# Four heads' row maxima leave PSUM in one copy and a transfer, and a group's maxima run two steps sooner

## The chip, the cores and the metric

The kernel runs on one core of a Trainium2 chip. The metric is the device time of one execution in microseconds (us); of three timed runs of the kernel before, the median is 1063.91 us (1063.22 to 1066.99). Engines are called by their short names: PE (TensorE, matmuls), DVE (VectorE), ACT (ScalarE), POOL (GpSimd), SP (SyncE, which issues transfers). A semaphore is a counter on which one engine waits for another.

## The reference, cut to what matters

One transformer layer on x of 2048 tokens by 512 channels: a layer norm with modulation, causal attention with 16 heads of 32 channels, a gated residual, a second modulated norm, and a feed-forward with 4-bit weights. The change is in the attention:

```python
qkv = x @ w_qkv + b_qkv
q, k, v = jnp.split(qkv, 3, axis=-1)
q, k, v = (heads(q), heads(k), heads(v))
attn = jnp.einsum('bhqd,bhkd->bhqk', q, k) * scale
attn = jnp.where(causal, attn, -jnp.inf)
attn = jax.nn.softmax(attn, axis=-1)
y = jnp.einsum('bhqk,bhkd->bhqd', attn, v)
y = y.transpose(0, 2, 1, 3).reshape(batch, seq_len, channels)
return y @ w_out + b_out
```

A softmax needs each query's maximum over its keys before any exponential. The kernel computes the scores twice: once to find the maxima, once to exponentiate.

## The kernel before, in words

**Stages.** Projections (to about 182 us of the span), attention (182 to 695 us), feed-forward (to the end). Each engine has its own list of instructions, in the order in which the code writes them; semaphores join them.

**Attention.** The 16 heads form four groups g of four heads (HG = 4); the 2048 queries form four chunks c of 512. A step is (g, c, k): for the four heads, 512 queries against one tile of 128 keys. Chunk c has 4(c+1) steps, so a group has 4 + 8 + 12 + 16 = 40 and there are 160 in all, numbered 0 to 159 in the list ROUND; START[g, c] is the number of a chunk's first step (START[1, 3] is 64). On a chunk's last four steps the causal mask cuts the tile, and only 512, 384, 256 and 128 columns are computed. In every step PE writes four tiles of scores into three PSUM banks used in turn (`sc_ps`, BR = 3), ACT takes the exponential of each (128x512, L757) into `prob`, and two steps later PE multiplies `prob` by the values (L1428, into `y_ps`) and by ones (L1440, into `sum_ps`). A bank can be written again once its reader is done: `readers` holds for each bank the semaphore and the count (the helper `wait_free`).

**Maxima.** Between these PE computes a second set of scores, one unit at a time: 128 queries of one head against up to 512 keys, in one of three banks `mx_ps` (L1355). DVE reduces each unit (L1020, or L1016 with the mask). PLAN[at] says which units run in step `at`: four in most steps, five or six in the first 21. When a chunk's last unit is in, DVE folds its partial maxima (L1027) and scales them to 16 bits (L1030, tile `max16`).

**The row.** The maxima must then get from one value per partition into a row: q_st, the stack of transposed queries, has a 97th partition (ROWM = 96) that holds the maxima, and k_st has a constant there, so that the scores matmul subtracts them. PE turns them with 16 small matmuls (L1388) into four rows of one `sc_ps` bank, at partitions 0, 32, 64 and 96; ACT copies these four one by one to partition 96 of q_st (L746, `rows` of ACT). ROWS_AT[at] says in which step: always one after a chunk's last unit. The ACT copies stand behind the four exponentials of that step and ahead of the next step's, and PE's bank waits for all four (`rows_read`). PE also waits for them before a chunk's first scores. The first chunk's row, (0, 0), is made during the projections; the other 15 at steps 0, 9, 21, 26, 34, 46, 62, 66, 74, 86, 102, 106, 114, 126 and 142.

**Other work in the same steps.** ACT copies `y_ps` and `sum_ps` out (L768, L772) in a chunk's second step, behind that step's exponentials; PE waits for it before the next chunk's first values product. ACT's queue also issues the loads of the next group's q, k and v (L872, L867), every second step from 6 to 18 of a group. SP folds the sums through memory; DVE inverts them (L1036) in the fifth step after a chunk's end, and multiplies y (L1042) in the eighth. DVE also decodes packed weights in some steps (L995, L1000), and POOL unpacks them.

## Time and profile before

| what | value |
|---|---|
| median of three timed runs | 1063.91 us (1063.22 to 1066.99) |
| profiled execution, its own time | 1059.48 us |
| its span | 1057.7 us |
| mean granted PE clock | 0.995 |
| busy share of the span: PE, DVE, ACT, POOL | 93%, 76%, 52%, 28% |
| attention (182.18 to 695.20 us of the span) | 513 us, 160 steps |

The span runs from the first instruction to the last; the profiled execution's own time is 1.8 us longer than it. Busy time of PE is modelled at the ends of matmuls, so it is read with the lengths of steps beside it. An idle time in brackets names what ended it.

### The profile page before, as it was taken

What the parts mean: (1) busy time and instruction counts of PE and PEld (TensorE: products, weight loads), DVE (VectorE), ACT (ScalarE), POOL (GpSimd) and SP (SyncE); (2) the same over time, 40 slices, a digit from 0 to 9 for tenths busy, and PEclk for the clock granted to TensorE, in tenths of its full rate; (3) what the DMA queues carried; (4) which work ended last, traced back from release to release, by engine and by line L of the source; (5) the groups of instructions that cost most, each with busy time, mean ns of one, the idle gap of its engine ahead of it and who ended that gap; (6) DMA issues with size and microseconds to landing.
All of it is one profiled execution on the core that took longest, in us unless ns stands there. A gap on an engine that the chain in (4) does not pass through costs nothing.

```text
span 1057.7 us, 24772 instructions
## 1 busy us (share of the span) xinstructions
PE 980.6 (93%) x10064; PEld 535.9 (51%) x10064; DVE 808.1 (76%) x1665; ACT 552.9 (52%) x1054; POOL 298.5 (28%) x310
## 2 busy tenths in 40 slices
PE   2999999899999999999999999988999989999996
PEld 1877776344444443444444354434555545655554
DVE  5887776797889888899887783257887797788675
ACT  3412212566767677666766677562444344254543
POOL 1000000110542221354322431025235245335444
PEclk9999999999999999999999999999999999999999
DMA  8454423532322521156212120050010011001002
GB/s 313 164 180 149 152 99 110 98 103 81 95 67 71 146 90 53 37 135 164 80 49 73 43 73 13 11 215 26 1 51 1 0 60 60 1 1 41 1 1 80
DMA packets 54167, 84.24 MB, mean 80 GB/s; under 512 B 9443, under 2 KB 29923, under 8 KB 53923
## 3 DMA queue, kind: packets, MB, share of 16 engines
q1 hardware_dynamic: 36370, 43.18, 12.5%
q10 hardware_dynamic: 12386, 19.42, 6.6%
q0 software_dynamic: 5296, 20.06, 6.3%
q8 instruction: 79, 1.29, 0.5%
q14 instruction: 36, 0.29, 0.1%
HBM read 58.52 MB, written 24.12 MB: 78 GB/s over the span
## 4 chain that ended last, share of the span: by engine, by line
PE 74%; DVE 10%; ACT 7%; issue 6%; DMA 3%; POOL 0%; SPq 0%; DVEq 0%; ACTq 0%; POOLq 0%
PE mx_ps L1355 9%; PE y_ps L1428 9%; PE sc_ps L1405 9%; PE sum_ps L1440 9%; PE qk_ps L1574 8%; PE d_ps L1490 5%; PE v_ps L1574 4%; PE d_ps L1491 4%; PE f_ps L1458 4%; DVE gu L1107 3%; ACT q_st L746 3%; PE acc_ps L1511 3%; PE acc_ps L1510 3%; PE acc_ps L1509 3%; ACT prob L757 3%
## 5 line engine op out<-in xcount | busy, mean ns | idle before, releaser
L757 ACT ACTIVATE prob<-sc_ps 128x512 f32<-128x512 f32 (+3 forms) x640 | 305.4, 534 | 171.7 <-PE sc_ps L1405 169.4
L1020 DVE TENSOR_REDUCE max_part<-mx_ps 128x1 f32<-128x512 f32 x384 | 255.1, 687 | 41.7 <-PE mx_ps L1355 38.4
L1355 PE MATMUL mx_ps<-k_st,q_st 96*32 96x512 f16 (+3 forms) x2560 | 229.7, 350 | 7.9 <-DVE max_part L1020 4.9
L1107 DVE SCALAR_TENSOR_TENSOR gu<-d_ps,sc,gu 128x512 f32<-128x512 f32 x264 | 190.8, 746 | 56.8 <-PE d_ps L1491 55.8
L1405 PE MATMUL sc_ps<-q_st,k_st 97*32 97x512 f16 (+3 forms) x2560 | 181.3, 348 | 9.4 <-ACT q_st L746 6.8
L1428 PE MATMUL y_ps<-prob,v_g 128*32 128x512 f32 (+3 forms) x1280 | 148.4, 531 | 1.7 <-ACT y L768 1.5
L1440 PE MATMUL sum_ps<-prob,ones 128*32 128x512 f32 (+3 forms) x1280 | 147.5, 528 | 1.1 <-issue 1.1
L788 ACT ACTIVATE gu<-a_ps,sc 128x512 f32<-128x512 f32 x88 | 60.4, 686 | 159.7 <-PE a_ps L1491 140.8
L1016 DVE CUSTOM_DVE_ANT_0 masked_out<-mx_ps,causal 128x128 f32<-128x128 f32 (+3 forms) x256 | 122.0, 486 | 26.6 <-PE mx_ps L1355 25.5
L1355 PEld LDWEIGHTS mx_ps<-k_st,q_st 96*32 96x32 f16 x2560 | 73.6, 95 | 121.9 <-DVE max_part L1020 39.1
L1405 PEld LDWEIGHTS sc_ps<-q_st,k_st 97*32 97x32 f16 x2560 | 74.6, 97 | 119.2 <-issue 44.4
L1490 PE MATMUL d_ps<-h_hi_c,w_gu 128*128 128x512 f16 x264 | 102.8, 389 | 18.4 <-DVE gu L1107 18.0
L1509 PE MATMUL acc_ps<-w_dn,h_hi 128*128 128x512 f32 x176 | 100.5, 571 | 0.4 <-POOL h_lo L646 0.4
L1491 PE MATMUL d_ps<-h_lo_c,w_gu 128*128 128x512 f16 x264 | 100.7, 382 | 0.0
L703 POOL TENSOR_SCALAR_AFFINE_SELECT prob<-prob 128x512 f32<-128x512 f32 x64 | 41.1, 643 | 187.0 <-ACT prob L757 187.0
L646 POOL TENSOR_TENSOR h_lo<-h,h_hi 128x512 fp32r<-128x512 f32 x43 | 55.2, 1284 | 110.2 <-ACT h_hi L803 110.2
L640 POOL TENSOR_TENSOR h<-h,gu 128x512 f32<-128x512 f32 x43 | 56.5, 1315 | 86.6 <-DVE gu L1107 54.9
L933 ACT ACTIVATE qf<-qk_ps,bias_qk 128x512 f32<-128x512 f32 x32 | 22.0, 687 | 99.3 <-PE qk_ps L1574 98.3
L1490 PEld LDWEIGHTS d_ps<-h_hi_c,w_gu 128*128 128x128 f16 x264 | 25.5, 96 | 88.7 <-DVE gu L1107 43.5
L1511 PE MATMUL acc_ps<-w_dn,h_lo 128*128 128x512 f32 x176 | 69.5, 395 | 0.0
L1510 PE MATMUL acc_ps<-w_dn_lo_sb,h_hi 128*128 128x512 f32 x176 | 69.2, 393 | 0.0
L1574 PE MATMUL qk_ps<-h_hi_a,w_hi 128*128 128x512 f32 x128 | 53.3, 416 | 4.7 <-DVE h_lo_a L1210 4.7
(148 smaller groups left out, 1375.4 us busy)
## 6 DMA issues: line engine op xcount, KB each, us to landing
packed<-in_packed POOLq DMA_DIRECT2D x24, 352.0 KB, 4.2
qk_parts<-qs SPq DMA_DIRECT2D x32, 256.0 KB, 2.2
mod_w<-in_wmod ACTq DMA_DIRECT2D x6, 1024.0 KB, 6.7
k_st<-qk_parts ACTq DMA_DIRECT2D x9, 512.0 KB, 4.7
q_st<-qk_parts ACTq DMA_DIRECT2D x9, 512.0 KB, 4.8
v_rows<-vf SPq DMA_DIRECT2D x16, 256.0 KB, 2.0
recip<-recip_row SPq DMA_DIRECT2D x16, 256.0 KB
y_cols<-y POOLq DMA_DIRECT2D x16, 256.0 KB, 2.6
```

What stands on the lines that cost most here:

```text
L757: nc.scalar.activation(prob[:, at % PR, j, lo(c, k):C], sc_ps[entry[0] % BR][:, lo(c, k):C], ACT.Exp).then_inc(prob_ready, 1)
L1016: nc.vector.tensor_tensor_reduce(masked_out[n % 2][:, 0:w], mx_ps[n % XR][:, 0:w], causal[:, C - w:C], 1.0, MASKED, ALU.add, ALU.max, max_ ...
L1020: nc.vector.reduce_max(max_part[:, t * HG + j, b:b + 1], mx_ps[n % XR][:, 0:w], X)\
L1107: nc.vector.scalar_tensor_tensor(out=gu[:, n % 2, s, :], in0=d_ps[m % DB][:, :], scalar=sc_gu[:, s * IT + n % IT, k:k + 1], in1=gu[:, n % ...
L1355: last = nc.tensor.matmul(mx_ps[bank][strip, 0:w], q_st[s][0:ROWM, j, q0 + m * HD:q0 + (m + 1) * HD], k_st[s][0:ROWM, j, b * C:b * C + w], ...
L1405: last = nc.tensor.matmul(bank[strip, a:C], k_st[s][0:ROWM + 1, j, k * P + m * HD:k * P + (m + 1) * HD], q_st[s][0:ROWM + 1, j, c * C + a: ...
L1428: nc.tensor.matmul(y_ps[j * HD:(j + 1) * HD, a:C], v_g[g % 2][:, k, j * HD:(j + 1) * HD], prob[:, at % PR, j, a:C], start=(k == 0), stop=( ...
L1440: last = nc.tensor.matmul(sum_ps[j * HD:(j + 1) * HD, a:C], ones[:, :], prob[:, at % PR, j, a:C], start=(k == 0), stop=(k == STEPS[c] - 1) ...
L1490: nc.tensor.matmul(out[:, :], w_gu[:, k, cols], h_hi[i % 2][:, k, :], start=True, stop=False)
L1491: nc.tensor.matmul(out[:, :], w_gu[:, k, cols], h_lo[i % 2][:, k, :], start=False, stop=True)\
L1509: nc.tensor.matmul(acc_ps[r][:, :], h1_hi[:, n % HB, toks], w_dn[:, t, :], start=(t == 0), stop=False)
L1574: last = nc.tensor.matmul(out[:, :], stat, mov, start=(f == 0 and m == 0), stop=(f == KT - 1 and m == 2))
```

## The change

The four copies of a row become one copy of partitions 0 to 96 of the bank (97x512, which takes along whatever stands between the four rows) into a new SBUF tile `row_stage`; ACT waits until its own copy has landed, and then issues a transfer that takes partitions 0, 32, 64 and 96 of it to the 97th partition of q_st. PE's bank is free after the copy (`rows_copied`); the scores of the chunk wait for the transfer (`rows_landed`). Before a copy ACT waits for the previous row's transfer, since `row_stage` is one tile. The first row, (0, 0), keeps four copies (the rest of the bank is unset then) and gets the transfer too; it waits for `mod_done`, since `row_stage` lies in a tile of the projections.

The plan ends each group's maxima sooner: group 0's in 20 steps instead of 21, the later ones' 40 steps each begin and end two steps earlier. The rows now come at steps 0, 8, 20, 24, 32, 44, 60, 64, 72, 84, 100, 104, 112, 124 and 140.

```diff
-        first, end = (0, START[0, 3] - 3) if g == 0 else (START[g - 1, 3] - 2, START[g, 3] - 2)
+        first, end = (0, START[0, 3] - 4) if g == 0 else (START[g - 1, 3] - 4, START[g, 3] - 4)
...
-        rows_read = sem("rows_read")
+        rows_copied = sem("rows_copied")
+        rows_landed = sem("rows_landed")
+        row_stage = sb("row_stage", 151552, [P, C], F16)
...
             def rows(g, c):
 
+                n = ROW_ORDER.index((g, c))
+                if n == 0:
+                    act.wait_ge(mod_done, 6)
+                else:
+                    act.wait_ge(rows_landed, 16 * n)
                 act.wait_ge(sc_ready, entry[0] + 1)
-                for j in range(HG):
-                    nc.scalar.copy(q_st[g % 2][ROWM:ROWM + 1, j, c * C:(c + 1) * C],
-                                   sc_ps[entry[0] % BR][j * HD:j * HD + 1, :]).then_inc(rows_read, 1)
+                for j in range(HG) if n == 0 else (0,):
+                    used = slice(j * HD, j * HD + 1 if n == 0 else P - HD + 1)
+                    nc.scalar.copy(row_stage[used, :], sc_ps[entry[0] % BR][used, :]).then_inc(rows_copied, 1)
+                act.wait_ge(rows_copied, n + HG)
+                act.dma_start(q_st[g % 2][ROWM:ROWM + 1, :, c * C:(c + 1) * C],
+                              row_stage[0:P:HD, :]).then_inc(rows_landed, 16)
                 entry[0] += 1
...
-                readers.append((rows_read, HG * copies[0]))
+                readers.append((rows_copied, copies[0] + HG - 1))
...
-                        pe.wait_ge(rows_read, HG * (ROW_ORDER.index((g, c)) + 1))
+                        pe.wait_ge(rows_landed, 16 * (ROW_ORDER.index((g, c)) + 1))
```

ACT's queue before, steps 60 to 66: the first CAST is the row of chunk (1, 3), in step 62; the second that of (2, 0), in step 66, behind the two copies of y and sums.

```order
L757 ACTIVATE prob<-sc_ps 128x512 x8
L757 ACTIVATE prob<-sc_ps 128x384 x4
L757 ACTIVATE prob<-sc_ps 128x256 x4
L746 CAST q_st_49<-sc_ps 1x512 x4
L757 ACTIVATE prob<-sc_ps 128x128 x4
L757 ACTIVATE prob<-sc_ps 128x512 x8
L768 COPY y<-y_ps 128x512
L772 COPY sums_sb<-sum_ps 128x512
L757 ACTIVATE prob<-sc_ps 128x512 x4
L746 CAST q_st_50<-sc_ps 1x512 x4
```

The same stretch of ACT's queue now (line numbers are ten higher from here on; L754 is the copy and L756 its transfer).

```order
L767 ACTIVATE prob<-sc_ps 128x512 x8
L754 CAST row_stage<-sc_ps 97x512
L756 DMA q_st_49<-row_stage 1x4x512
L767 ACTIVATE prob<-sc_ps 128x384 x4
L767 ACTIVATE prob<-sc_ps 128x256 x4
L767 ACTIVATE prob<-sc_ps 128x128 x4
L767 ACTIVATE prob<-sc_ps 128x512 x4
L754 CAST row_stage<-sc_ps 97x512
L756 DMA q_st_50<-row_stage 1x4x512
L767 ACTIVATE prob<-sc_ps 128x512 x4
L778 COPY y<-y_ps 128x512
L782 COPY sums_sb<-sum_ps 128x512
```

The row of (1, 3) has moved from the step before a chunk's end to a step of full width; that of (2, 0) from behind the copies of y and sums to ahead of them, into the chunk's first step.

DVE's queue before, steps 59 to 61: the multiplication of y (of chunk (1, 1)), and ten rows later the fold of the maxima of (1, 3).

```order
L1042 TENSOR_TENSOR y<-y,recip 128x512
L1020 TENSOR_REDUCE max_part<-mx_ps 128x1 x2
L1016 ISA masked_out_60,max_part<-mx_ps,causal 128x512
L1016 ISA max_part 128x1
L1020 TENSOR_REDUCE max_part<-mx_ps 128x1 x3
L1016 ISA masked_out_60,max_part<-mx_ps,causal 128x512
L1016 ISA max_part 128x1
L1020 TENSOR_REDUCE max_part<-mx_ps 128x1 x3
L1016 ISA masked_out_60,max_part<-mx_ps,causal 128x512
L1016 ISA max_part 128x1
L1027 TENSOR_REDUCE row_max<-max_part 128x16
```

The same place of DVE's queue now.

```order
L1052 TENSOR_TENSOR y<-y,recip 128x512
L1030 TENSOR_REDUCE max_part<-mx_ps 128x1 x2
L1026 ISA masked_out_60,max_part<-mx_ps,causal 128x512
L1026 ISA max_part 128x1
L1037 TENSOR_REDUCE row_max<-max_part 128x16
L1040 TENSOR_SCALAR max_73<-row_max 128x16
```

The multiplication of y stays in its step; the fold of the maxima has moved up to four rows behind it.

## Rows read from the trace of the kernel before

**Rows 1.** The page's chain of work that ended last, by engine
```profile
PE 74%; DVE 10%; ACT 7%; issue 6%; DMA 3%; POOL 0%; SPq 0%; DVEq 0%; ACTq 0%; POOLq 0%
```

**Rows 2.** Windows: from:to, length, then busy us (instructions) of each engine
```profile
374.63:378.09 3.46, 3.46 (x53) 1.78 (x48) 3.17 (x6) 2.17 (x4) 1.99 (x3) 1.00 1.09 326
...
215.79:222.85 7.06, 6.84 (x125) 2.96 (x120) 5.68 (x13) 5.25 (x12) 1.55 (x3) 1.00 0.39 112
256.73:263.17 6.44, 5.60 (x100) 2.41 (x96) 2.59 (x11) 5.26 (x12) 1.20 (x3) 1.00 0.01 3
269.79:277.69 7.90, 7.28 (x117) 2.82 (x112) 6.49 (x20) 7.73 (x15) 4.67 (x5) 1.00 0.42 118
297.90:305.76 7.86, 7.27 (x118) 2.96 (x113) 6.37 (x14) 6.54 (x12) 5.69 (x6) 1.00 0.31 88
333.01:340.71 7.70, 7.21 (x117) 2.75 (x112) 7.63 (x16) 7.33 (x14) 2.73 (x3) 1.00 0.73 191
384.80:390.71 5.91, 5.00 (x117) 2.66 (x113) 3.29 (x18) 4.51 (x12) 1.30 (x3) 1.00 0.01 4
458.23:466.51 8.28, 7.21 (x116) 2.65 (x112) 8.21 (x15) 7.49 (x14) 6.13 (x7) 1.00 0.83 205
587.88:595.89 8.01, 7.53 (x116) 2.89 (x112) 7.47 (x15) 7.68 (x15) 3.38 (x4) 1.00 0.14 49
639.91:645.47 5.56, 4.46 (x84) 1.85 (x80) 3.59 (x8) 4.51 (x12) 1.23 (x3) 1.00 0.01 3
```

**Rows 3.** The row copies' line: ns min/median/max; who waited for it (us, times)
```profile
L746 ACT CAST q_st<-sc_ps x64: 572/576/578, 161.8 to 643.8; 1x512 f16<-1x512 f32 x64
...
  PEld sc_ps L1405: 14.4, 14
  PE sc_ps L1405: 6.8, 10
```

**Rows 4.** ACT's timeline, steps 64 and 65: start, length, instruction, [idle before it <-releaser]
```profile
391.15 4.57 ACT L757 ACTIVATE prob<-sc_ps 128x512 f32<-128x512 f32 x8 [0.81 <-PE sc_ps L1405]
395.60 0.59 ACT L768 COPY y<-y_ps 128x512 f32<-128x512 f32 x1
```

**Rows 5.** PE's timeline, steps 66 and 67
```profile
396.34 1.06 PE L1428 MATMUL y_ps<-prob,v_g 128*32 128x512 f32 x8 [0.17 <-ACT y L768]
...
401.26 0.40 PE L1405 MATMUL sc_ps<-q_st,k_st 97*32 97x512 f16 x4 [0.43 <-ACT q_st L746]
```

**Rows 6.** ACT's and POOL's timelines: a transfer's issue, and one behind POOL's own result
```profile
184.97 0.50 ACTq L953 DMA_DIRECT2D k_st<-in_minus_unit  x1
...
271.15 0.58 POOL L598 DMA_DIRECT2D down_scale<-in_down_scales  x1 [0.30 <-POOL down_val L582]
```

**Rows 7.** L1388's line: what it waited for (us, times); timelines of POOL and DVE, step 74
```profile
  DVE max L1030: 4.7, 9
...
424.50 1.54 POOL L582 TENSOR_TENSOR down_val<-code,down_scale 128x704 f32<-128x704 f16 x1
...
424.56 1.52 DVE L1030 TENSOR_SCALAR max<-row_max 128x16 f16<-128x16 f32 x1
```

**Rows 8.** DVE's timeline, step 124
```profile
584.97 0.25 DVE L1036 RECIPROCAL folded<-folded 128x16 f32<-128x16 f32 x1 [2.64 <-DMA folded<-sums_row]
```

**Rows 9.** PE's timeline, step 1; a window (granted clock behind POOL's) of steps 1 to 3
```profile
187.76 0.35 PE L1405 MATMUL sc_ps<-q_st,k_st 97*32 97x384 f16 x4 [1.75 <-ACT q_st L746]
...
188.00:194.00 6.00, 5.58 (x72) 2.24 (x72) 3.26 (x8) 2.64 (x8) 1.25 (x2) 0.72 0.98 79
```

**Rows 10.** Transfers: count, KB each, median us to landing; the chain's one of 576 us
```profile
q_st<-qk_parts ACTq DMA_DIRECT2D x9, 512.0 KB, 4.8
...
recip_row<-folded SPq DMA_DIRECT2D x16, 8.0 KB, 1.5
...
sc<-in_scales SPq DMA_DIRECT2D x1, 22.0 KB, 13.2
...
576.18 6.80 DMA sums_row<-sums_sb
```

## The prediction, made before the changed kernel ran

> **What bounds the kernel now.** I read the chain of waits first: PE carries 74% of what ended last, ACT 7%, and no other engine much [rows 1]. Then I cut the attention into steps, from the first scores matmul of one to that of the next, and counted PE's work in each in groups: one group is four strips of 512 columns. Four heads' scores are four groups, a full unit of maxima is one, the two fp32 products with `prob` are four each, the 16 turning matmuls of a row are one; narrower tiles count by their width. A plain step is 4 + 4 + 8 = 16 groups and lasts 3.46 us (first row of [rows 2]), so a group costs 0.216 us and PE has no gap. A step of the attention that is longer than 0.216 us times its groups is lost time, and I looked where it lies.
>
> It lies at the rows. In pairs (the row's step and the next), length less work: 9-10 has 29.75 groups, 7.06 - 6.43 = 0.63; 21-22, 23 groups, 6.44 - 4.97 = 1.47; 26-27, 30 groups, 7.90 - 6.48 = 1.42; 34-35, 31.5 groups, 7.86 - 6.80 = 1.06; 46-47, 31.5, 0.90; 62-63, 21, 1.37; 86-87, 31.5, 1.48; 126-127, 31.5, 1.21; 142-143, 18, 1.67 [rows 2]. The other five pairs repeat these: 66-67 and 106-107 as 26-27, 74-75 and 114-115 as 34-35, 102-103 as 62-63. The sum of the 14 is 11.21 + 2 x 1.42 + 2 x 1.06 + 1.37 = 17.5 us. The row at step 0 is apart (below).
>
> Two causes show. After a row ACT is busy 4 x 0.576 = 2.30 us with copies that PE's third bank waits for: PE stood 14.4 + 6.8 us until a row copy's end, 24 times, counted partly double between weight load and matmul [rows 3]. And in some rows' own steps PE waits for `max16`: 4.7 us in 9 waits, and DVE's L1030 took 1.52 us there beside POOL's 1.54 us of L582, with the same end [rows 7].
>
> **The change, part by part.** *Fifteen rows: four copies become one.* A 97x512 copy is bounded by the 1x512 at 0.576 us [rows 3] and the 128x512 at 0.59 [rows 4]; I take 0.58. PE's bank is free after it, 1.72 us sooner, while PE works on sums and maxima meanwhile: the wait for the bank goes. ACT is not free yet, since the transfer's issue waits for ACT's own copy, and the next exponentials stand behind it. The wait is not shown on ACT; it lies between nothing and POOL's 0.30 us; the issue between nothing (beside a running exponential) and 0.50 us [rows 6]. I take 0.1 + 0.4 and hold both ends: a row costs ACT 1.1 us (0.6 to 1.4) instead of 2.3.
>
> The trace has no issue that waits for ACT's own copy, and row 184.97 shows only one that ran beside other work [rows 6]. The Trainium skill ("DMA: Bandwidth & Descriptors", section "Anatomy of one DMA — SWDGE (gpsimd) path") says that the DMA engines do not wait on semaphores and that any such wait happens on the issuing sequencer: it speaks against the change, since ACT then stands. By it ACT pays all of the 0.5 us, as the sum has it.
>
> *Seven rows now stand in steps of (nearly) full width, in front of no copy of y:* 20, 32, 60, 72, 100, 112, 140 (before: 21, 34, 62, 74, 102, 114, 142). A full step has 3.46 us of PE against 2.17 of ACT [rows 2]; 1.1 more fits, also in 140, where no maxima are left and PE has 13 groups, 2.81 us, save some tenths that the next, narrower steps absorb. What stays is the wait for `max16`: DVE folds the maxima one step after a decode in five of the seven, and behind a multiplication of y in all; a fold that meets POOL's work is late by 1.35 us, of which PE saw about 0.5. I take 0.25 for each (0 to 0.6). Their pairs lose 1.47 + 1.06 + 1.37 + 1.06 + 1.37 + 1.06 + 1.67 = 9.06 now, and 1.75 then: gain 7.3 (4.9 to 9.0).
>
> *The row of (0, 2), from 9 to 8:* gain 0.6.
>
> *Six rows now stand in a chunk's first step:* 24, 44, 64, 84, 104, 124 (before two steps on). This is the bad place. In steps 64 and 65 ACT makes eight exponentials in 4.57 us without a gap and goes straight into the copy of y [rows 4], while PE has narrow tiles and already waits 0.17 us for that copy [rows 5]. The row's 1.1 us goes in ahead of it, and nothing hides it: the copy of y is 1.1 us later, PE's values product with it. So five of the six lose 1.3 us, and win back 1.42 (three), 0.90 and 1.48 less this. At 44 and 84 the shifted units are narrower (partial masks of the next chunk), which spares DVE some tenths in step 45 and 85. At 124 DVE stands 2.64 us for the folded sums [rows 8] and PE behind it; ACT catches up there, and 0.9 of the 1.21 is gained. Sum 3 x 0.12 - 0.4 + 0.2 + 0.3 + 0.9 = 1.4 (between -1, with 1.4 us on ACT and the longer stalls that follow, and 3.5, with 0.6).
>
> *The row of (0, 1), in step 0 as before.* PE stood 1.75 us for the bank, and its clock then fell: over 188 to 194 us the mean is 0.72, so 0.28 x 2 x 6 = 3.4 us at 1.2 GHz [rows 9]. At half the clock 3.4 us do 1.7 us of work. Without the stall I expect 0.5 us to wait for the first exponential and no fall: 1.2 + 1.7 = 2.9. DVE has five or six units in each of these steps and will hold some of it; I take 2.3 (0.5 to 3.6).
>
> The granted clock fell behind that one stall of 1.75 us; behind the other rows it is 1.00 [rows 2], also right after the wait for the folded sums [rows 8]. The Trainium skill ("TensorE: Matmul & The Clock Gate", section "Part 1: The HAM clock gate") says that TensorE's clock follows how busy it was just before, so that an idle stretch brings the half rate; this trace agrees at step 1 and shows no fall at step 125. By that rule the 1.7 us come back; where other idle time in steps 1 to 4 suffices, they don't.
>
> *Transfers.* 4 KB. The nearest row, 8 KB, lands in 1.5 us; the 512 KB loads on the same queue in 4.8; the worst, issued at 186 us among the gate rows, in 13.2 [rows 10]. Nine rows have at least eight steps until their chunk, over 20 us: no cost. Six have four: issued some 3 us into the row's step they have 8 to 11 us, less in 140 (about 6). I put them at 2 to 5 us, hidden, except (0, 1), issued at about 186.3 beside that 13.2 us one and needed at about 194: 0.2 us on the mean.
>
> *The rest.* The first row, (0, 0), is made between projections, where ACT waits for PE; its issue and the wait for `mod_done` (reached a chunk before) cost nothing. If that cover were gone, it would be 0.5 us. SP's and POOL's queues don't change. PE's and DVE's work is the same, moved; group 0's units are packed into 20 steps, and in steps 10 to 13 (narrow tiles, DVE the slower) this costs 0.3.
>
> Sum: 7.3 + 0.6 + 1.4 + 2.3 - 0.2 - 0.3 = 11.1 us off the profiled execution's 1059.5, to 1048.4. That execution is 4.4 us below the median of the runs; off 1063.9 it is 1052.8. I say 1053.
>
> **The rivals.** *The backlog moves instead of going.* If the wait and issue cost ACT 1 us rather than 0.5, each of the five first-step rows loses 0.5 more, each full-step row 0.1 to 0.3, and the `max16` waits come to 0.6: 11.1 - 2.5 - 1.2 - 2.5 = 5, 1059. For it: ACT has no gap in rows 4. Against: issues beside work took 0.50 and less.
>
> *The start gives nothing.* The clock falls anyway and the row of (0, 1) lands late, by up to 186.3 + 13.2 - 194 = 5.5 us. With 0.5 for 2.3 and 2 us late, 7.5 us are left: 1056. For it: the 13.2 us row. Against: steps 0 to 4 hold most of that burst on other queues.
>
> *It goes better.* ACT pays 0.7, no fold is hit, the start gives 3.6: 9 + 0.6 + 3 + 3.6 = 16, 1048.
>
> *Slower: late landings.* The six transfers with four steps wait behind others at 13 us each: PE stands at the chunk's first scores for 5.5 us in (0, 1), 2 in (0, 2), about 5.5 in (0, 3), (1, 3) and (2, 3), 7 in (3, 3): 31 us against 11, 1084. It decides from a mean landing of about 10 us on (the gain is gone at 10.3). Against: the longest small transfer in the chain of waits after 200 us took 6.8, behind two 1024 KB loads [rows 10]; each load ahead of a row is 512 or 1024 KB and issued up to two steps before it.
>
> *It doesn't do what it says* would be a copy whose time grows with its partitions; the 1- and 128-partition rows differ by 0.02 us, so I give it nothing.
>
> **How the numbers follow.** Forecast 0.58 (gain 8 to 14, own range 1050 to 1056); backlog 0.14 (1057 to 1061); start 0.13 (1055 to 1058); better 0.10 (1047 to 1050); late 0.05. The range 1048.5 to 1061 leaves out the late case and half of the better one. What a measurement of this kernel can tell from no change is 0.5%, 5.3 us: faster holds the forecast, the start, the better and a third of the backlog (0.86); I give 0.84, within it 0.12, slower 0.04.
>
> **What would show it.** Each step by the changed profile: one copy of about 0.58 us for each of 15 rows, and the gap from its end to the next exponential (0.5 us); steps 60-61, 72-73, 100-101 and 140-141 within 0.3 us of 0.216 us times their groups; PE's wait for the copy of y at 26, 46, 66, 106 grown from 0.17 to about 1.3 us; no idle time of PE until a row's transfer lands; clock 1.00 over steps 1 to 3. It is wrong if ACT's gap is over 1 us, if PE waits at a chunk's first scores, or if the first-step rows cost more than the 1.42 us that they cost now.

## The result: 3 to 4.5 us less, not 11

The changed kernel takes 1059.57 us (median of 20 runs, 1054.66 to 1064.7); the kernel before, beside it, 1062.27 us (20 runs, 1059.52 to 1068.6). The medians differ by 2.7 us; the ratio of the two, with its 95% interval, is 0.9958 (0.9945 to 0.9971), which is 4.5 us. Either is within the 0.5% that a measurement of this kernel tells from no change, and less than half of the 11 us forecast. Below, each version has its own runs of the kernel before beside it, whose medians go from 1059.38 to 1061.92 us; so a distance between two versions is given by their medians and by their ratios, and where the two differ the ratios are the fairer.

The profiled execution took 1060.89 us, 1.4 us more than the profiled one of before; its span is 1059.1 us and its mean granted PE clock 0.984 (0.995 before). The chain of what ended last, to be read beside [rows 1] ("another core or an unknown queue" is what the view calls a releaser that it does not find):

```profile
PE 75%; DVE 9%; issue 5%; DMA 5%; ACT 4%; another core or an unknown queue 0%; ACTq 0%; POOL 0%; SPq 0%; DVEq 0%; POOLq 0%
```

ACT fell from 7 to 4%, as the change intends; DMA rose from 3 to 5%. That is the result in one line: a wait for ACT was traded for a wait for transfers, but not for the transfers of the change.

To see where, I cut the attention as in the forecast and take lost time over stretches of steps: length less 0.2133 us times groups. (The forecast took 0.216 us, a plain step's 3.46 us over its 16 groups. The smaller unit leaves a plain step 0.05 us of loss; differences between two kernels change by less than 0.1 us.) Windows of the kernel after (from:to, length, busy us of PE, PEld, DVE, ACT, POOL, then granted clock, DMA share, GB/s), of steps 0-5, 11-13, 60-61, 64-67 and 88-94:

```profile
182.25:207.77 25.52, 19.16 (x312) 8.46 (x308) 17.64 (x45) 10.93 (x26) 4.32 (x7) 0.87 0.55 90
225.70:237.32 11.62, 9.66 (x168) 4.61 (x164) 9.05 (x21) 5.03 (x13) 1.20 (x2) 0.85 0.47 116
383.49:389.44 5.95, 5.95 (x117) 3.05 (x112) 4.15 (x20) 4.36 (x9) 1.24 (x3) 1.00 0.33 124
394.67:407.00 12.33, 11.31 (x212) 6.01 (x208) 10.07 (x32) 9.93 (x19) 2.17 (x3) 1.00 0.12 34
468.77:495.92 27.15, 22.05 (x345) 10.14 (x341) 19.16 (x41) 13.51 (x30) 13.27 (x16) 0.94 0.60 150
```

The same stretches of the kernel before:

```profile
182.18:204.61 22.43, 17.95 (x306) 8.22 (x301) 16.29 (x42) 12.70 (x29) 4.33 (x7) 0.92 0.55 102
222.85:231.00 8.15, 7.72 (x161) 3.84 (x157) 8.11 (x20) 5.04 (x13) 1.15 (x3) 1.00 0.54 152
390.71:403.25 12.54, 11.72 (x217) 5.45 (x209) 10.05 (x34) 11.71 (x22) 2.25 (x3) 1.00 0.11 33
466.51:488.68 22.17, 20.76 (x345) 8.88 (x341) 19.90 (x44) 13.51 (x30) 12.45 (x15) 1.00 0.60 165
```

In steps 60-61, where a row now stands, PE is busy for the whole 5.95 us, 0.2 us over its groups. Steps 64-67 gained nothing (1.66 us lost before, 1.67 now). The three stretches with the clock at 0.87, 0.85 and 0.94 are longer than before. Lost time of those stretches and of the rest, in us, from the profiled execution of each kernel (a second profile of each, taken in one later session on one chip, stands beside it):

| steps | what is there | before | again | after | again |
|---|---|---|---|---|---|
| 0-5 | row (0,1), gates' transfers | 8.56 | 7.65 | 11.28 | 8.86 |
| 11-13 | recip of chunk (0,0) | 0.95 | 0.95 | 4.15 | 4.86 |
| 20-23, 32-36, 60-63, 72-75, 100-103, 112-115, 140-144 | seven rows, moved to steps of (nearly) full width | 10.43 | 10.45 | 2.57 | 3.28 |
| 24-27, 44-47, 64-67, 84-87, 104-107, 124-127 | six rows, moved to a chunk's first step | 12.48 | 12.13 | 10.73 | 10.77 |
| 88-94 | recip of chunk (2,0) | 2.91 | 3.65 | 7.68 | 6.47 |

The seven rows gave 7.9 us and the six 1.75; steps 11-13 and 88-94 took 3.2 + 4.8 back, and the start 2.7 where it was to give 2.3. The rest of the attention differs by tenths.

The second profiles took 1059.22 us (before) and 1057.32 us (after). A single profile of this kernel stands a few us from the next, so the timed runs decide and the profiles say where.

> The kernel before, profiled once more, to see which stalls repeat. Theory A (the saving at the rows is real and shows as predicted; what is lost is lost to transfers: at the start all engines stand until a burst of transfers drains, and later a round trip of the sums loses its place ahead of a 512 KB load): the row pairs lose 17.5 us again within 0.5 us, all engines stand until about 195 us, and recip_row (8 KB) lands in 1.4 us in each early chunk. Theory B (the row transfers themselves delay the other transfers): the same for this kernel. If stalls of 3 us come and go here too, the two profiles differ by chance, and their difference can't be explained step by step.

> The changed kernel, profiled once more. A: steps 20, 32, 60, 72, 100, 112 within 0.6 us of PE's work, first-step rows losing about 1.6 us again; all engines stand until 195 to 197 us in step 3; the waits of steps 11 and 92 (1.9 and 3.3 us) depend on whether recip_row is issued before the load beside it, so each may be there or not, together with a recip_row landing of 3.5 to 4.5 us. B: the waits of steps 11 and 92 are there each time, since the row transfers are.

### The profile page after: what moved, and what is told of

The parts are those of the page before. It is cut to its first block, busy times and chain, and to the rows that moved or that the text cites. A ratio compares the mean times of both kernels' runs of the same rounds, so it can differ in the third digit from the quotient of the medians.

```text
span 1059.1 us, 24759 instructions
## 1 busy us (share of the span) xinstructions
PE 981.4 (93%) x10064; PEld 556.1 (53%) x10064; DVE 801.7 (76%) x1665; ACT 525.8 (50%) x1009; POOL 298.5 (28%) x310
## 4 chain that ended last, share of the span: by engine, by line
PE 75%; DVE 9%; issue 5%; DMA 5%; ACT 4%; another core or an unknown queue 0%; ACTq 0%; POOL 0%; SPq 0%; DVEq 0%; POOLq 0%
PE y_ps L1438 10%; PE mx_ps L1365 10%; PE sum_ps L1450 9%; PE sc_ps L1415 9%; PE qk_ps L1584 8%; PE d_ps L1500 5%; PE v_ps L1584 4%; PE d_ps L1501 4%; PE f_ps L1468 4%; DVE gu L1117 3%; PE acc_ps L1521 3%; PE acc_ps L1520 3%; PE acc_ps L1519 3%; ACT prob L767 2%; PE a_ps L1500 1%
## 5 line engine op out<-in xcount | busy, mean ns | idle before, releaser
L1365 PE MATMUL mx_ps<-k_st,q_st 96*32 96x512 f16 (+3 forms) x2560 | 236.5, 353 | 15.2 <-DVE max_part L1030 14.2
L1415 PE MATMUL sc_ps<-q_st,k_st 97*32 97x512 f16 (+3 forms) x2560 | 185.3, 351 | 3.6 <-ACT prob L767 3.4
L1450 PE MATMUL sum_ps<-prob,ones 128*32 128x512 f32 (+3 forms) x1280 | 150.0, 533 | 0.0
L1365 PEld LDWEIGHTS mx_ps<-k_st,q_st 96*32 96x32 f16 x2560 | 80.8, 96 | 120.3 <-DVE max_part L1030 46.1
L1415 PEld LDWEIGHTS sc_ps<-q_st,k_st 97*32 97x32 f16 x2560 | 80.9, 98 | 106.5 <-issue 45.1
```

The source lines that it names most:

```text
L1365: last = nc.tensor.matmul(mx_ps[bank][strip, 0:w], q_st[s][0:ROWM, j, q0 + m * HD:q0 + (m + 1) * HD], k_st[s][0:ROWM, j, b * C:b * C + w], ...
L1415: last = nc.tensor.matmul(bank[strip, a:C], k_st[s][0:ROWM + 1, j, k * P + m * HD:k * P + (m + 1) * HD], q_st[s][0:ROWM + 1, j, c * C + a: ...
L1450: last = nc.tensor.matmul(sum_ps[j * HD:(j + 1) * HD, a:C], ones[:, :], prob[:, at % PR, j, a:C], start=(k == 0), stop=(k == STEPS[c] - 1) ...
```

## First cut: the copy or the plan?

Two kernels took the change apart. *The copy alone* has one copy and the transfer, with the plan of before; *the plan alone* has the new plan and four copies:

```diff
# copy alone, against the changed kernel
-        first, end = (0, START[0, 3] - 4) if g == 0 else (START[g - 1, 3] - 4, START[g, 3] - 4)
+        first, end = (0, START[0, 3] - 3) if g == 0 else (START[g - 1, 3] - 2, START[g, 3] - 2)
# plan alone: the reverse of this, on the kernel before
```

> One copy and a transfer for each row, but the old plan (rows at steps 0, 9, 21, 26, 34, 46, 62, 66 and so on). A: the rows behind the copies of y and sums stand in wide steps and lose 0.3 us instead of 1.4, those in narrow steps 0.2 to 0.5 instead of 1.4, so the 14 pairs win 13 us (more than the 9 to 10 of the changed kernel), the max16 waits stay; of this 0 to 8 us is lost again to the transfers: 5 to 12 us faster than before. B: the row transfers cost as much as in the changed kernel, 4 us faster or less.

> The old four copies, but the plan two steps sooner. A: 2.3 us of copies in the full-width steps lose 0.5 each (seven rows, 9 us before), and 2.5 us in each of five first steps (7 us before), so the pairs lose 17 to 19 us as before: no difference, between 2 us faster and 3 us slower. B says the same of it.

Copy alone: 1050.67 us (5 runs), ratio 0.990 (0.9884 to 0.9917), 10.4 us faster; a kernel whose row transfers delay the others, the rival, was to gain 4 us or less. Plan alone: 1072.95 us (4 runs), 1.0107 (1.0087 to 1.0127), 11.3 to 11.9 us slower, where no difference was expected. So the copy and its transfer are worth the whole forecast by themselves, and the plan, which I had taken to help them, costs 11 us with four copies and 6 to 9 with one.

In the plan alone the price is plain to see in a chunk's first step. ACT's timeline in steps 64 and 65:

```profile
396.66 2.38 ACT L746 CAST q_st<-sc_ps 1x512 f16<-1x512 f32 x4
399.06 2.06 ACT L757 ACTIVATE prob<-sc_ps 128x512 f32<-128x512 f32 x4
400.99 0.62 ACT L768 COPY y<-y_ps 128x512 f32<-128x512 f32 x1
```

and PE's at the end of it:

```profile
399.09 0.40 PE L1405 MATMUL sc_ps<-q_st,k_st 97*32 97x512 f16 x4 [1.50 <-ACT q_st L746]
```

Its steps 64-67 lose 3.98 us against 1.66 before, and its six such stretches 21.5 against 12.5. With one copy the new place loses 1.67 (after) and the old place 0.63 (copy alone). I had compared the new place with the *old copies'* loss there. The right comparison for the plan is with the one copy at the old place: on the six first-step rows the copy alone loses 8.8 us and the changed kernel 10.7. On the other side the seven full-width rows lose 3.6 in the copy alone and 2.6 after. On the rows the plan costs 0.9 us (1.9 less 1.0); the rest of its price lies in places where no row stands.

Where a first-step row bites is not quite as forecast. In the second profile of after PE stands 0.58 us for an exponential at 397.14 us, and 0.44 us for the copy of y at 399.18; the forecast had 1.3 us for the copy of y alone.

## Second cut: a small transfer that comes 0.14 us too late

Chunk (0,0)'s reciprocals travel in step 8: DVE inverts the sums, SP issues `recip_row` (8 KB), and when that has landed, `recip` (256 KB, from `recip_row` to all partitions), for which DVE's multiplication of y waits. At the same point ACT issues the 512 KB load of the next group's q. The timelines of before:

```profile
214.21 0.32 SPq L495 DMA_DIRECT2D recip_row<-folded  x1
214.51 0.32 ACTq L872 DMA_DIRECT2D q_st<-qk_parts  x1
215.62 0.58 SPq L498 DMA_DIRECT2D recip<-recip_row  x1
```

and of after, in one list with DVE's inversion and what the multiplication then waited:

```profile
217.00 0.68 DVE L1030 TENSOR_REDUCE max_part<-mx_ps 128x1 f32<-128x512 f32 x1
217.60 0.24 DVE L1046 RECIPROCAL folded<-folded 128x16 f32<-128x16 f32 x1
217.73 0.32 ACTq L882 DMA_DIRECT2D q_st<-qk_parts  x1
217.87 0.32 SPq L497 DMA_DIRECT2D recip_row<-folded  x1
222.39 0.58 SPq L500 DMA_DIRECT2D recip<-recip_row  x1
...
228.73 0.69 DVE L1052 TENSOR_TENSOR y<-y,recip 128x512 f32<-128x512 f32 x1 [1.35 <-DMA recip<-recip_row]
```

Before, `recip_row` is issued 0.30 us ahead of the load and landed after 1.4 us. After, it is 0.14 us behind and took 4.5 us: by the semaphores in the trace the load landed at 222.17 and `recip_row` at 222.37. The chain of waits of after, start and length, has the two one behind the other:

```profile
217.87 4.50 DMA recip_row<-folded
222.39 6.32 DMA recip<-recip_row
```

DVE stands, the maxima queued behind the multiplication are late, PE waits for them, and PE's clock falls (0.85 over steps 11-13). What put `recip_row` behind is the plan: group 0's maxima in 20 steps put one more unit (0.68 us) ahead of DVE's inversion.

A lost race does not cost the same everywhere. The plan alone lost this one too (0.14 us behind, 4.55 us until `recip` could go out) and lost only 1.75 us in steps 11-13, 0.8 more than before. In the copy alone, further down, it cost 6.3 us.

In steps 87-92 the race is lost on an earlier leg of the round trip, when the sums come back (`folded`, 8 KB). In after:

```profile
467.16 0.56 POOL L608 DMA_DIRECT2D packed<-in_packed  x1
467.73 0.32 SPq L492 DMA_DIRECT2D folded<-sums_row  x1
471.19 0.31 ACTq L882 DMA_DIRECT2D q_st<-qk_parts  x1
473.31 0.25 DVE L1046 RECIPROCAL folded<-folded 128x16 f32<-128x16 f32 x1 [2.94 <-DMA folded<-sums_row]
473.59 0.33 SPq L497 DMA_DIRECT2D recip_row<-folded  x1
```

and the chain of waits there:

```profile
467.73 5.56 DMA folded<-sums_row
...
473.59 3.56 DMA recip_row<-folded
477.15 0.02 issue
477.16 7.58 DMA recip<-recip_row
```

`folded` is issued 0.57 us behind POOL's 352 KB load `packed` and lands at 473.29 us, 0.2 us after it; in the kernel before it went out 2.45 us ahead of that load, and DVE did not wait for it. DVE now stands 2.94 us ahead of the inversion, so `recip_row` goes out 2.40 us behind ACT's load (before: 0.42 us ahead) and again lands 0.2 us after it. Here it is not the inversion's place in DVE's queue that puts `recip_row` behind. What moved SP's issues against POOL's was not traced further.

The Trainium skill ("DMA: Bandwidth & Descriptors", section "Queues, rings and completion order") says that a DMA engine takes turns between the queues that have work, a packet at a time. Turns alone do not give the time of landing: in this trace the 8 KB landed 0.2 us after the 512 KB, so for planning the measured 1.4 against 4.5 us counts.

Two kernels moved something out of the way. One issues the loads a step later, so that `recip_row` has nothing beside it; the other makes the six first-step rows two steps later:

```diff
# loads one step later
-    LOAD_AT = 6
+    LOAD_AT = 7
# the six rows two steps later, behind the copies of y and sums
-                ROWS_AT[at + 1].append(x[:2])
+                row_at = at + 3 if at + 1 in START.values() else at + 1
+                ROWS_AT[row_at].append(x[:2])
...
```

> The changed kernel with the seven loads of a group's q, k and v issued at steps 7, 9, ... 19 instead of 6, 8, ... 18. Theory C (the shifted plan puts one more unit of maxima ahead of DVE's inverted sums in step 8, so that recip_row is issued 0.14 us behind a 512 KB load instead of 0.3 us ahead of it, and lands in 4.5 to 5 us instead of 1.4): recip_row lands in under 2 us in step 8, the waits of steps 11-12 (3.2 to 3.9 us) go, and of steps 89 and 92 (5 to 6.5 us) 2 to 5 us: 1059.6 - 6 = 1053.5, 1051 to 1056. Rival C2 (DVE is simply later, and the order of the two transfers doesn't matter): the waits stay, 1058 to 1061.

> The changed kernel's plan, but the six rows that stand in a chunk's first step are turned, copied and sent two steps later, behind the copies of y and sums, where the kernel before has them. Theory D (in a first step the row's 1.2 us of ACT delay the copy of y, and PE with it): these rows lose 0.4 us instead of 1.6 each, 5 to 6 us faster than the changed kernel: 1054. Rival D2 (the maxima two steps sooner are what costs there, by DVE's share): the pairs keep over 1 us each and the time stays within 2 us of 1059.6.

With the loads a step later: 1060.46 us (12 runs), 0.9992 (0.998 to 1.0004), where 6 us less than the changed kernel were expected; by its ratio it is 3.6 us slower than that kernel, by its median 0.9. Yet the mechanism shows: `recip_row` was alone in step 8, at 215.76 us, `recip` went out 1.4 us later, and steps 11-13 lost 1.39 instead of 4.15. Other transfers took the collision over: steps 95-99 lost 4.5 us (0.3 before), 48-56 3.6 (1.1), 88-94 still 6.6. Moving the load moves the race. With the six rows late: 1057.79 us (9 runs), 0.9954 (0.9937 to 0.997), the changed kernel's ratio, where 5 to 6 us less were expected; the first-step stretches fall (64-67 from 1.67 to 0.97), but 124-127 rises from 2.7 to 4.5 and the waits at 11-13 (4.75) and 88-94 (6.5) stay.

Then the race by itself. One kernel moves DVE's inversion ahead of the step's first quarter of maxima; another gives group 0 its old plan and leaves the others' new:

```diff
# inversion first
-                    maxima(todo[a:b])
                     for (g, c), start in START.items():
                         if at == start + STEPS[c] + TURN and part == 0:
                             invert_sums(g * NC + c)
+                    maxima(todo[a:b])
+                    for (g, c), start in START.items():
                         if at == start + STEPS[c] + SCALE and part == 0:
                             scale_heads(g * NC + c)
# group 0 as before
-        first, end = (0, START[0, 3] - 4) if g == 0 else (START[g - 1, 3] - 4, START[g, 3] - 4)
+        first, end = (0, START[0, 3] - 3) if g == 0 else (START[g - 1, 3] - 4, START[g, 3] - 4)
```

> The changed kernel, with VectorE's inversion of the four sums (DVE L1036 and its neighbours, at the head of the transfer that brings recip_row) moved ahead of the step's first quarter of maxima, nothing else. Race theory: the 8 KB recip_row transfer lands in 4.5 to 5 us where it is issued 0.14 us behind the 512 KB q_st load, and in 1.4 us where it is issued ahead of it; one unit of maxima (0.7 us) sooner puts it ahead again in step 8, so steps 11 and 12 lose at most 0.7 us together instead of 3.9 to 4.6, and step 92 may gain as well: 3 to 6 us less than the changed kernel, about 1054 to 1056 us. Rival (the maxima of the denser plan are what TensorE waits for in steps 11 and 12): the loss stays where it is, or grows since the maxima come later, and the time is 1059 to 1061 us.

> The changed kernel with the maxima of group 0 planned as in the kernel before, and the later groups as in the change. Race theory: VectorE's inversion in step 8 has one unit of maxima fewer ahead of it, recip_row is again issued ahead of the load, and steps 11 and 12 lose 0.7 us instead of 3.9 to 4.6; the six rows in a chunk's first step and the steps 89 to 92 stay as in the changed kernel, so it ends 3 to 4 us below it, at 1055 to 1057 us. Rival (the race is decided by the start of the stage, not by the plan): the loss in steps 11 and 12 stays, 1059 to 1061 us.

Inversion first: 1052.81 us (6 runs), 0.9923 (0.9906 to 0.9939), 6.8 us below the changed kernel by the medians and 3.7 by the ratios, whose intervals do not meet. Its timeline in step 8:

```profile
213.21 0.25 DVE L1046 RECIPROCAL folded<-folded 128x16 f32<-128x16 f32 x1
213.48 0.32 SPq L497 DMA_DIRECT2D recip_row<-folded  x1
213.94 0.32 ACTq L882 DMA_DIRECT2D q_st<-qk_parts  x1
214.88 0.58 SPq L500 DMA_DIRECT2D recip<-recip_row  x1
```

`recip_row` is ahead again and lands in 1.4 us; steps 11-13 lose 1.39, steps 88-94 4.03 (there too `recip_row` goes out ahead, by 0.54 us, and lands in 1.8 us). Group 0 as before: 1054.12 us (6 runs), 0.9932 (0.9917 to 0.9948), 5.5 us below the changed kernel by the medians and 2.8 by the ratios, whose intervals just meet; steps 11-13 lose 0.95, exactly as before, and 88-94 stay at 8.03, since the later groups' plan is unchanged. By the ratios both are near what was expected (3 to 6, and 3 to 4 us). For steps 11-13 the rival (the loss belongs to the denser maxima) falls: with the same maxima, in another order, all but 0.4 us of it is gone.

## Third cut: the start

At the start of the attention SP sends out the gates (`gate_row`, strided) and loads the output bias and the scales; then it waits for `gate_row` to land and issues `gate_rows`. In after, the timelines of PE, SP, DVE and ACT show this:

```profile
192.35 0.82 PE L1438 MATMUL y_ps<-prob,v_g 128*32 128x384 f32 x8
196.51 0.33 SPq L484 DMA_DIRECT2D gate_rows<-gate_row  x1
196.59 0.69 DVE L1030 TENSOR_REDUCE max_part<-mx_ps 128x1 f32<-128x512 f32 x1 [4.52 <-remote]
197.14 0.45 ACT L767 ACTIVATE prob<-sc_ps 128x128 f32<-128x128 f32 x2 [5.82 <-remote]
197.34 0.62 PE L1365 MATMUL mx_ps<-k_st,q_st 96*32 96x512 f16 x4 [4.17 <-DVE max_part L1030]
```

DVE, ACT and PE stand for over 4 us ("remote" is the view's word for a releaser that it does not find), and start again within a microsecond of SP's issue of `gate_rows`, which waits for the landing of `gate_row`. None of the three waits for a gates' transfer in these steps. The kernel before has shorter stops in the same stretch (DVE idle 1.78, 1.32 and 1.42 us, behind PE). To test it, the gates' transfers were moved to step 30, with either plan:

```diff
# the four transfers, taken from the attention's start
...
+                if at == START[0, 3] + 6:
+                    sp.wait_ge(step_done, START[0, 3] + 6 + NSTEP + PR)
+                    send_gates()
+                    load_gates()
```

> One copy and transfer per row with the old plan, and the gates' transfers (4-byte writes to memory, the broadcast back, bias and scales) sent at step 30 instead of at the attention's start. Theory A (all engines stand at the start until gate_row, the transfer with 4-byte pieces, has landed, about 12.5 us into the attention, so that nothing faster before it counts): steps 0 to 5 take 18 us instead of 22.2, and a stop of up to 4 us may appear near step 30 instead; 0 to 4 us faster than the same kernel without it (1050.7). Rival A2 (it is the sum of the transfers at that time, the packed weights' loads among them): the stop at the start stays for over half, and the time is 1050 to 1051. Rival A3 (DVE's five to six units per step bound the start anyway): no stop, but steps 0 to 5 take over 21 us.

> The changed kernel with the gates' transfers at step 30. A: steps 0 to 5 take 18 to 19 us instead of 23 to 25.5, clock 1.00 there; the recip_row race of steps 8 and 88 is as before, so 4 to 6 us of 1059.6 come back: 1054 to 1056. A2: within 1.5 us of 1059.6.

Copy alone with late gates: 1047.45 us (4 runs), 0.9869 (0.9849 to 0.9888), 3.2 us below copy alone; the changed kernel with late gates: 1053.51 us (6 runs), 0.992 (0.9895 to 0.9946), 6 us below the changed kernel by the medians and 4 by the ratios. Both pairs of intervals meet at their ends. Steps 0-5 lose 4.0 instead of 11.3 or 8.9 us with the new plan, and the clock over 182 to 202 us is 1.00 instead of 0.87 (in the second profile of after it did not fall there either). With the old plan these steps lose 5.4 instead of 8.3 us, and there the clock still fell, at 188.7 us. At the new place the stop is smaller: steps 32-36 lose 2.0 instead of 0.8. So most of the start's loss hangs on the gates' burst. Four transfers were moved together, and which of them counts is not shown. Under the burst, saving ACT 1.2 us gave nothing that the profiles show: copy alone loses 8.3 us in steps 0-5, the kernel before 8.6 and 7.7. What it gives without the burst is open, since the four copies were not run with late gates.

What exactly the engines stand for stays open too. The trace of after holds no update of any semaphore, by an engine or a transfer, between 191.32 and 196.19 us (in the second profile between 190.51 and 193.88); the kernel before has no gap over 1.5 us in these steps. Whether none was made in that time or none was recorded, the trace does not say.

## Fourth cut: what a row costs ACT, and taking it away

ACT's timeline in steps 64 and 65, second profile of after, to be read beside [rows 4]:

```profile
395.27 0.58 ACT L754 CAST row_stage<-sc_ps 97x512 f16<-97x512 f32 x1
395.89 0.50 ACTq L756 DMA_DIRECT2D q_st<-row_stage  x1
396.49 2.06 ACT L767 ACTIVATE prob<-sc_ps 128x512 f32<-128x512 f32 x4 [0.63 <-ACT row_stage L754]
398.41 0.62 ACT L778 COPY y<-y_ps 128x512 f32<-128x512 f32 x1
```

From 395.27 to 396.49, 1.22 us (forecast 1.1): 0.58 of copy, 0.04 of wait, 0.50 of issue, 0.10 until the next exponential. The wait for ACT's own copy is nearly free; the issue behind it is not. So one kernel puts the issue behind the next exponential:

```diff
+                if n:
+                    pending.append((n, g, c))
...
+                    if j == 0 and pending:
+                        send_row(*pending.pop())
```

> The changed kernel, with ScalarE's issue of a row's transfer put behind the first exponential of the next part of the step instead of straight behind the copy that fills row_stage. If the issue and the 0.63 us in which ScalarE stands behind it are what a row costs in a chunk's first step, each of those steps loses about 0.5 us less, the six together 2 to 3 us, and the time is 1056.5 to 1058 us. Rival (what costs there is the copy itself, or the exponentials that come before the copy of y): no change, 1059 to 1060 us. If the row is late for the scores that need it, full-width steps lose more than 0.05 us and the time rises.

1052.3 us (6 runs), 0.9921 (0.9901 to 0.994), 7.3 us below the changed kernel by the medians and 3.9 by the ratios, where 2 to 3 were expected. ACT's timeline at the same place:

```profile
390.21 0.59 ACT L754 CAST row_stage<-sc_ps 97x512 f16<-97x512 f32 x1
390.68 0.62 ACT L775 ACTIVATE prob<-sc_ps 128x512 f32<-128x512 f32 x1
390.83 0.50 ACTq L765 DMA_DIRECT2D q_st<-row_stage  x1
391.37 1.57 ACT L775 ACTIVATE prob<-sc_ps 128x512 f32<-128x512 f32 x3
```

The issue runs beside the exponential. The next exponential starts 0.47 us after the copy does, and the copy with four exponentials takes 2.73 us (390.21 to 392.94) instead of 3.28 (395.27 to 398.55). The first-step stretches lose 0.5 us less each (64-67: 1.67 to 1.11), five of them 2.5 us together, as expected. The rest of the gain is elsewhere: steps 0-5 lose 6.5 instead of 11.3 or 8.9, with the clock at 1.00, and 11-13 lose 2.45 instead of 4.15 or 4.86, although `recip_row` was again behind the load. I had not forecast these. Whether the later issue itself does it was tested on the old plan, where no row stands in a first step and `recip_row` goes out first:

> The one copy and transfer with the plan of the kernel before and the row's issue behind the next exponential, nothing else (1050.67 us without that). The rows of the old plan that stand second in a chunk lose 0.4 to 0.65 us; if the issue was their price, 1 to 3 us less, 1048 to 1050 us. If the 7 us that the later issue took from the changed kernel were the rows of a chunk's first step and what came with the race in step 8, this one gains little: 1050 to 1051 us.

1049.6 us (6 runs), 0.9907 (0.9885 to 0.9929), against 0.990 without it: no gain that can be told; its rows lose what they lost. So the 4 to 7 us of the new plan are the first-step rows and what came with them at the start and in step 11; how these last divide is not shown by a run.

Copy alone shows one more thing. Its profiled run, at 1055.95 us the slowest of its five, lost the race once, in step 48:

```profile
339.56 0.31 ACTq L882 DMA_DIRECT2D q_st<-qk_parts  x1
...
339.71 0.33 SPq L497 DMA_DIRECT2D recip_row<-folded  x1
344.73 0.55 SPq L500 DMA_DIRECT2D recip<-recip_row  x1
```

0.15 us behind: 5.0 us instead of 1.4, and 0.3 us after the load had landed (344.39); step 52 lost 6.3 us. The old plan is near the edge there too.

## The best version, and what the plan is worth in it

The best kernel has the one copy and transfer with the old plan, late gates, inversion first and the later issue. Its twin differs by the plan alone.

> The one copy and transfer with the plan of the kernel before, the gates' transfers moved out of the start of the attention stage (step 30), the row's issue behind the next exponential and VectorE's inversion ahead of the first quarter of maxima. The version without the last two took 1047.45 us. If both add what the theory gives them here (the rows of old places lose 0.5 us each, and no lost race in steps 48 to 52), 1044 to 1047 us; if they only move which transfer loses, 1047 to 1050 us.

> The changed kernel with all three corrections (gates' transfers in step 30, the row's issue behind the next exponential, VectorE's inversion first): it differs from the version that took 1044.76 us by the plan alone. Theory (the plan's costs are the race, the start and the issue; its gains are rows in full-width steps that lose 0.05 us): with the costs gone, old and new plan stand within 2 us, 1043 to 1047 us, with the first-step rows at about 1.0 us each against 0.4, and the old plan's losses at 87, 88 and 124 gone. Rival (the new plan costs more than that by itself): 1048 to 1052 us.

Old plan: 1044.76 us (4 runs), 0.9846 (0.9826 to 0.9866), 16.6 us below the kernel before. New plan: 1045.35 us (6 runs), 0.9877 (0.9851 to 0.9903). The medians differ by 0.6 us, the ratios by 3.3, and the intervals overlap: with its three costs gone the new plan is not shown to be better or worse. In the new plan's profile steps 0-5 lose 3.0 us, 11-13 1.39, 64-67 1.13 (old plan: 2.7, 0.95, 0.63). Not as expected: step 88 (1.78) and step 124 (2.23) still lose time, where I had the old plan's losses there gone; DVE stands for the folded sums ahead of the inversion, 2.89 us at 88 and 2.40 us at 124, and now all four quarters of maxima stand behind that wait. The old plan has this wait at 124 alone (3.02 us, and 2.56 lost; its step 88 loses 1.36 without it). Against late gates alone the other two corrections brought the new plan 8.2 us by the medians and 4.6 by the ratios (0.992 to 0.9877, whose intervals overlap a little), and the old plan 2.7 us, which its intervals (0.9849 to 0.9888, 0.9826 to 0.9866) do not settle.

## Why the prediction was wrong, step by step

- *Method.* Right as a measure: it places the difference between the two profiles to a few tenths. "It lies at the rows" was half of it. By the forecast's own unit the attention of before loses some 37 us (leaving out the four steps with PE's output products, 145, 148, 151 and 154); the rows' 14 pairs are 17.5 of these and steps 0-5 8.4.
- *One copy of 0.58 us, 1.1 us of ACT in all.* Right: 0.58 and 1.22 us. The wait was smaller (0.04 for 0.1) and the issue at its full 0.50, with 0.10 us behind it. ACT's idle time agrees with the rule of the Trainium skill quoted there ("DMA: Bandwidth & Descriptors", section "Anatomy of one DMA — SWDGE (gpsimd) path"), that a wait is the issuing sequencer's (0.63 us), and the later issue shows that most of it came from the place in the queue.
- *Seven full-width rows, +7.3.* Measured 7.9, in the second pair 7.2. Steps 60-61, 72-73 and 100-101 are within 0.2 us of PE's work. The `max16` wait showed up in step 32 (0.6) and once in 60 (0.8).
- *Row (0,2), +0.6.* Measured 0.4 (steps 6-10: 0.86 to 0.44).
- *Six first-step rows, +1.4.* Measured 1.75, at 84 and 124 above all. The size was near, the waits were not: no 1.3 us for the copy of y, but 0.4 for it and 0.6 for an exponential. And the term hid the choice: the same rows with one copy at their old place gain 3.7.
- *The start, +2.3.* Failed: -2.7 in the profile, -1.2 in the second. The step "without the stall I expect 0.5 us and no fall" had the wrong cause: PE's 1.75 us at the row [rows 9] was one of several stops under the gates' burst, and in the changed kernel a longer one came behind it. With the burst moved, these steps lost 4.0 us and the clock did not fall. The rival "the start gives nothing" (1056) had this step nearly right and its reason in part: the clock fell in the first profile (0.87) and not in the second (no stretch at the lower level before 227.9 us), and no engine waited for the row.
- *The row's transfers, -0.2.* Right, and better: no engine waited for one (the view of who waited for L756 is empty). The slower rival, late landings, had no part.
- *Group 0 denser, -0.3.* Failed, by ten times: 3.2 us at 11-13. The denser maxima by themselves cost 0.4 (inversion first: 1.39 against 0.95); the race cost the rest. I priced the maxima on DVE's time, and not what else in DVE's queue they push back: the inversion, behind it an 8 KB transfer, and that against a load. "The rest" said that SP's and POOL's queues don't change. Their order doesn't; the moment of one issue did.
- *Steps 88-94.* Not in the sum at all; 4.8 us, 2.8 in the second pair. The same kind of race, two groups later, lost first by `folded` to POOL's load and then by `recip_row` to ACT's.
- *Backlog moves*, the rival at 1059, hit the number by luck: it had ACT's price at 1.6 us, and that was 1.22. That the time lies inside the stated range is luck of the same kind.

Rows together: 7.9 + 0.4 + 1.75 = 10.1 (in the second pair 9.0) against the forecast's 9.3. What failed is what is not a row: start, race, and 88-94, -10.7 us in this profile and -7.9 in the second pair, against a forecast of +1.8.

## What to carry to other kernels

When an edit moves work in an engine's queue, list the transfers whose issue hangs on something behind that work, and how many tenths of a microsecond they are ahead of a large load on another queue: in the steps compared here a lead of 0.3 us was worth between 0.4 and 6 us. A change of two parts is priced part by part against each other's new state, not each against the old kernel; here the copy alone was worth 10 us and the shift, made for its sake, took 6 of them (by the ratios). A wait that sits in a crowded stretch is only worth removing once it is known that nothing else holds the same engines there: take the burst away first.

## What the runs showed of the hardware that I had not expected

- An 8 KB transfer issued 0.14 to 0.15 us after a 512 KB load on another engine's queue landed in 4.5 to 5.0 us, 0.2 to 0.3 us after the load; issued 0.30 us ahead of it, in 1.4 us. An 8 KB load 0.57 us behind POOL's 352 KB took 5.56 us and landed 0.2 us after that one.
- While the gates' transfers were under way (a strided store of 4 KB, issued at 185.24 us and landed at 196.49, and three more), DVE, ACT and PE stood together for over 4 us, without waiting for their data; with the four moved away, the same steps of the changed kernel had no such stop. The cause is open.
- A transfer that ACT issued behind its own copy cost ACT 0.63 us of idle time, 0.50 of it the issue; with one exponential in between, 0.55 us of that was saved.
- Behind stalls of 1 to 4 us at 11-13 and 0-5 the granted clock fell to means of 0.85 and 0.87, partly at 1.2 GHz; in the second profile of the same kernel, and in the one with the later issue, the mean stayed at 1.00 over steps 0-5 in spite of stops. At half the clock that is 1.7 us lost over steps 11-13 and 3.3 over steps 0-5; what decides whether the clock falls is not shown here.
